# Folding the values into the output weights for four heads of the last sequence instead of sixteen, with a new front and a new order

### What is the reference?

```python
x = _layernorm(x + mixer(x))          # rmsnorm, conv, silu, projections, scan in chunks, head mix, gate
def xattn(queries, keys, values, ...):
    Q = (queries @ Wq + bq)           # per head, 8 wide
    K = (keys @ Wk + bk)
    V = (values @ Wv + bv)
    scores = einsum('bhqe,bhke->bhqk', Q, K) / sqrt(8)
    top_vals, top_idx = jax.lax.top_k(scores, 32)     # of 128 keys
    scores = full(-inf).at[..., top_idx].set(top_vals)
    A = softmax(scores, axis=-1)
    context = einsum('bhqk,bhke->bhqe', A, V)
    return context.reshape(B, L, 128) @ Wo + bo
x = _layernorm(x + xattn(x, ctx, ctx, ...))
x = _layernorm(x + ffn(x))            # fixed_quant, 128 -> 512 -> relu -> 128
```

### What was edited?

`times_v` uses V times Wo only for heads 12 to 15 of sequence 3 (units 30 and 31). Units 24 to 29 are treated as those of the other sequences: values with a column of ones, then copy, inversion, normalisation, transposition and Wo over 96 rows, added into the same bank. `sum_of_top` remains for units 30 and 31. The zeros of `qT` are set by VectorE ahead of the list instead of by GpSimd; the table `vec` is loaded from ScalarE's queue, ahead of its table load, instead of SyncE's; two steps of the chunk decay go. A new step `idle` puts 56 matmuls without use among the units; `pad` has 25 instead of 43, `warm` 72 instead of 56. ORDER is new throughout; its beginning and end are shown.

```diff
 LAST_SEQ = SB - 1
-FIRST_FOLDED = LAST_SEQ * NG
+FOLDED = UNITS - KG // HG
+OWN = H - KG
 K = 4
 CHUNK = 32
 NCH = S // CHUNK
...
-TAIL_FROM = 8
-PAD = (1, 8, 2, 3, 3, 2, 2, 1, 3, 1, 1, 3, 1, 3, 1, 8,)
+WARM = (8, 1, 2, 2, 3, 6, 7, 5, 3, 2, 3, 18, 3, 9,)
+TAIL_FROM = 10
+IDLE = (9, 12, 5, 2, 6, 1, 3, 4, 1, 3, 3, 2, 5,)
+PAD = (9, 4, 2, 2, 2, 6,)
...
 ORDER = [(step, int(n)) for step, n in (each.split(".") for each in """
-    warm.0 xs_turn.0 setup_idents.0 squares.0 rms.0 xs.0 setup_keys.0 setup.0 xn.0 conv.0 warm.1 ctx_turn.0 warm.2
-    wqc.0 conv_exp.0 x_turn.0 ctxT_copy.0 conv_cap.0 conv_sigmoid.0 setup_mix.0 warm.3 project_dt.0 wqc_copy.0
-    silu.0 dt_exp.0 project_kv.0 project_values.0 k_copy_low.0 dt_cap.0 project_gate.0 rope.0 softplus.0 xT_copy.0
-    warm.4 kw.0 rope_sum.0 cum.0 gate_exp.0 vin.0 bias.0 squares.1 cap_cum.0 kw_copy.0 chunk_cum.0 decay.0
-    gate_cap.0 rms.1 chunk_decay.0 warm.5 mk.0 decays.0 xs.1 ctx_turn.1 state.0 chunk_exps.0 bias_copy.0
-    setup_marks.0 seed.0 mk_copy.0 ctxT_copy.1 warm.6 xs_turn.1 carry_cum.0 carry.0 gate_sigmoid.0 raw_start.0 xn.1
...
-    out_sum.0 neg_max.30 turn_gaps.30 neg_max.31 top.126 exps.29 out_mean.0 signs.30 weigh.30 top.127 last_exps.31
-    rank.30 xq_turn.1 times_v.29 barred.30 probs.31 sum_of_top.30 xqT_copy.1 sum_of_top.31 pad.15 bar_rest.30
-    ffn_residual.1 exps.30 hidden.1 h_round.1 times_v.30 probs_turn.31 probs_turn.32 exps.31 clip_hidden.1 exps.32
-    out_spread.0 warm.8 times_v.31 times_v.32 hidden_bias.2 attn_sum.2 out_rstd.0 attn_rstd.2 out_offset.0 x2.2
-    out.0 clip_x2.2 relu.1 warm.9 xq_turn.2 xqT_copy.2 warm.10 ffn_out.1 hidden.2 out_sum.1 ffn_residual.2
-    clip_hidden.2 out_mean.1 out_spread.1 out_rstd.1 warm.11 ffn_out.2 out_offset.1 out.1 out_sum.2 out_rstd.2 out.2
+    xs.0 setup_idents.0 squares.0 rms.0 setup.0 warm.0 x_turn.0 warm.1 xs_turn.0 xn.0 conv.0 warm.2 ctx_turn.0
+    warm.3 wqc.0 warm.4 project_kv.0 conv_exp.0 ctxT_copy.0 conv_cap.0 xT_copy.0 setup_keys.0 conv_sigmoid.0 warm.5
+    project_dt.0 setup_marks.0 k_copy_low.0 silu.0 dt_exp.0 project_values.0 bias.0 wqc_copy.0 dt_cap.0 rope.0 kw.0
+    softplus.0 bias_copy.0 cum.0 mixer_residual.0 rope_sum.0 project_gate.0 kw_copy.0 vin.0 cap_cum.0 squares.1
+    decay.0 gate_exp.0 chunk_cum.0 chunk_decay.0 decays.0 gate_cap.0 warm.6 ctx_turn.1 mk.0 state.0 chunk_exps.0
+    setup_mix.0 rms.1 seed.0 mk_copy.0 xs.1 carry_cum.0 gate_sigmoid.0 carry.0 warm.7 raw_start.0 setup_wo.0
...
+    weigh.29 top.122 rank.29 x2.1 times_v.28 barred.29 top.123 clip_x2.1 top.124 neg_max.30 x2_round.1 idle.11
+    bar_rest.29 exps.29 neg_max.31 gaps.30 sum_of_top.30 top.125 idle.12 times_v.29 falls.30 xq_turn.1 turn_gaps.30
+    ctx_copy.3 top.126 hidden_bias.1 inverse.3 on_turn.2 signs.30 normalise.3 top.127 last_exps.31 rank.30 weigh.30
+    oT_copy.2 probs.31 xqT_copy.1 attn_out.2 barred.30 bar_rest.30 sum_of_top.31 ffn_residual.1 hidden.1 exps.30
+    times_v.30 h_round.1 probs_turn.31 probs_turn.32 exps.31 clip_hidden.1 exps.32 warm.10 times_v.31 times_v.32
+    hidden_bias.2 warm.11 xq_turn.2 attn_sum.2 attn_rstd.2 relu.1 x2.2 clip_x2.2 ffn_out.1 xqT_copy.2 out_sum.1
+    warm.12 hidden.2 ffn_residual.2 out_mean.1 clip_hidden.2 out_spread.1 out_rstd.1 out_offset.1 warm.13 ffn_out.2
+    out.1 out_sum.2 out_rstd.2 out.2
...
-        ATTN_BANK = (ps_e, ps_b, ps_ctx)
-        HIDDEN_BANKS = ((ps_b, ps_c), (ps_e,), (ps_scores,))
+        ATTN_BANK = (ps_e, ps_b, ps_e)
+        HIDDEN_BANKS = ((ps_b, ps_c), (ps_b,), (ps_scores,))
...
-        vwo, wo_part = sb("vwo", [P, H, D]), sb("wo_part", [P, QUADRANTS, D])
-        top_exps, sums, log_sums = sb("top_exps", [P, HG, TOPK]), sb("sums", [P, NG, HG]), sb("log_sums", [P, NG, HG])
+        vwo, wo_part = sb("vwo", [P, KG, D]), sb("wo_part", [P, D])
+        top_exps = sb("top_exps", [P, HG, TOPK])
+        sums, log_sums = (sb(n, [P, UNITS - FOLDED, HG]) for n in ("sums", "log_sums"))
...
+        def own_heads(b):
+
+            return H if b < LAST_SEQ else OWN
...
-            sp.dma_start(vec[:, :], early[:, :]).then_inc(q["early_loaded"], 16)
...
             def chunk_decay(self, g):
 
                 which = MIXER_GROUPS[g]
-                r, cdv = crows(which), by_seq(cd, which)
                 self.e.wait_ge(*m[g].at("cdr_ready"))
-                self.st.done(self.e.tensor_scalar(cd[:, r], cdr[:, r], 80.0, None, ALU.min))
-                self.st.wait()
-                self.st.done(self.e.tensor_tensor(by_seq(cm, which), cdv,
-                                                  cdv[:, :, 0:1].broadcast_to([P, len(which), NCH]), ALU.subtract))
-                self.st.wait()
-                self.st.done(self.e.tensor_scalar(cn[:, r], cm[:, r], 20.0, None, ALU.min))
+                self.e.wait_ge(q["masks_set"], 1)
+                self.st.done(self.e.tensor_scalar(by_seq(cn, which)[:, :, 1:], by_seq(cdr, which)[:, :, 1:], 20.0, None,
+                                                  ALU.min))
                 self.st.wait()
...
             def setup_mix(_):
 
-                st.done(g_.memset(qT[:, :, :, :], 0.0))
-                st.wait()
+                g_.wait_ge(q["dve_steps"], 1)
...
             def setup_wo(_):
 
-                st.done(g_.memset(wo_part[:, :, :], 0.0))
+                st.done(g_.memset(wo_part[:, :], 0.0))
                 g_.wait_ge(q["setup_done"], 1)
                 g_.wait_ge(q["w_loaded"], 16)
                 st.wait()
-                for n in range(QUADRANTS):
-                    rows = slice(32 * n, 32 * n + 32)
-                    st.done(g_.tensor_copy(wo_part[rows, n, :], wo_sb[rows, :]))
+                rows = slice(DH * OWN, P)
+                st.done(g_.tensor_copy(wo_part[rows, :], wo_sb[rows, :]))
                 st.wait()
                 g_.nop().then_inc(q["setup_done"], 1)
...
             def neg_max(u):
-                if u < FIRST_FOLDED:
+                if u < FOLDED:
                     return
...
             def normalise(b):
+                n = own_heads(b)
                 g_.wait_ge(q["rden_ready"], b + 1)
-                g_.tensor_tensor(on[:, b, :, :], ctxo[:, b % 2, :, 0:DH],
-                                 rden[:, b % 2, :].unsqueeze(2).broadcast_to([P, H, DH]), ALU.mult)\
+                g_.tensor_tensor(on[:, b, 0:n, :], ctxo[:, b % 2, 0:n, 0:DH],
+                                 rden[:, b % 2, 0:n].unsqueeze(2).broadcast_to([P, n, DH]), ALU.mult)\
                     .then_inc(q["on_ready"], 1)
...
+            def padding():
+
+                st.done(v.memset(qT[:, :, :, :], 0.0))
...
             def v_attn_copy(g):
-                own = [b for b in MIXER_GROUPS[g] if b != LAST_SEQ]
+                which = MIXER_GROUPS[g]
                 if g == 0:
                     a.wait_ge(q["first_v_made"], 1)
-                ins = copy(vaug[:, part(own), :, 0:DH],
-                           wide(KEYS_BANK[g], own, AT[g]).rearrange("p (b h d) -> p b h d", h=H, d=DH))
-                if own != list(MIXER_GROUPS[g]):
-
-                    for j in range(KG):
-                        ins = copy(vmaskT[:, j, :], KEYS_BANK[g][:, token(len(own), AT[g])],
-                                   bias=bvmask[:, j:j + 1], scale=keymask[:, j:j + 1])
-                ins.then_inc(m[g].sem("v_ready"), 1)
-
-            def fold_copy(n):
-                a.wait_ge(q["fold_ready"], n + 1)
-                copy(vwo[:, KG * n:KG * (n + 1), :], KEYS_BANK[-1][:, :].rearrange("p (h d) -> p h d", d=D))\
+                copy(vaug[:, part(which), :, 0:DH],
+                     wide(KEYS_BANK[g], which, AT[g]).rearrange("p (b h d) -> p b h d", h=H, d=DH))\
+                    .then_inc(m[g].sem("v_ready"), 1)
+
+            def vT_copy(_):
+
+                a.wait_ge(q["fold_ready"], 1)
+                for j in range(KG):
+                    ins = copy(vmaskT[:, j, :], KEYS_BANK[-1][:, token(0)], bias=bvmask[:, j:j + 1],
+                               scale=keymask[:, j:j + 1])
+                ins.then_inc(q["fold_copied"], 1)
+
+            def fold_copy(_):
+                a.wait_ge(q["fold_ready"], 2)
+                copy(vwo[:, :, :], KEYS_BANK[-1][:, :].rearrange("p (h d) -> p h d", d=D))\
                     .then_inc(q["fold_copied"], 1)
...
             def ctx_copy(b):
-                a.wait_ge(q["pv_done"], NG * (b + 1))
+                n = own_heads(b)
+                a.wait_ge(q["pv_done"], min(NG * (b + 1), FOLDED))
                 wait(a, q["on_ready"], b - 1)
-                copy(ctxo[:, b % 2, :, :], ps_ctx[:, 0:H * (DH + 1)].rearrange("p (h d) -> p h d", h=H))\
+                copy(ctxo[:, b % 2, 0:n, :], ps_ctx[:, 0:n * (DH + 1)].rearrange("p (h d) -> p h d", h=n))\
                     .then_inc(q["ctx_copied"], 1)
 
             def inverse(b):
 
+                n = own_heads(b)
                 a.wait_ge(q["ctx_copied"], b + 1)
-                st.done(a.activation(log_den[:, b % 2, :], ctxo[:, b % 2, :, DH], ACT.Ln))
```

(109 more changed lines are left out.)

80 lines of the change are left out of this document (24 added, 56 removed).

### What does the profiler show before the change?

How to read it: one execution, slowest core, us unless ns; L and a number is a source line. 1 busy time by engine, 2 the same in 40 slices (tenths; PEclk the granted TensorE clock), 3 DMA queues, 4 the chain that set the end, 5 groups by cost and what they waited for, 6 DMA issues and landing times.

```text
span 139.7 us, 3358 instructions; the slowest of 8 cores (136.8 to 139.7 us)
## 1 busy us (share of the span) xinstructions
PE 121.2 (87%) x836; PEld 94.8 (68%) x836; DVE 117.3 (84%) x697; ACT 115.3 (83%) x390; POOL 93.0 (67%) x192
## 2 busy tenths in 40 slices
PE   6597777999987989979897999999899989889990
PEld 3574565867764889846684868796677779767750
DVE  0548588999999999899998999999999999962342
ACT  5066887899889998669999577988999999999872
POOL 7989558679969849979798448363653975450410
PEclk9999997799999999999999599999999999999998
DMA  2981000000000000000000000000000000000011
GB/s 53 213 240 63 2 5 0 5 0 0 0 2 0 5 0 2 0 0 7 0 0 0 0 5 5 2 0 0 5 2 0 0 0 7 0 0 2 5 38 38
DMA packets 3069, 2.46 MB, mean 18 GB/s; under 512 B 229, under 2 KB 2794, under 8 KB 3050
## 3 DMA queue, kind: packets, MB, share of 16 engines
q1 hardware_dynamic: 3050, 2.25, 6.2%
HBM read 1.99 MB, written 0.26 MB: 16 GB/s over the span
## 4 chain that ended last, share of the span: by engine, by line
PE 31%; DVE 26%; ACT 24%; issue 8%; POOL 5%; DMA 2%; SPq 0%; ACTq 0%; POOLq 0%; DVEq 0%
DVE top L842 10%; DVE rest L862 10%; PE ps_probsT L1449 9%; PE ps_scores L1449 6%; PE ps_d L1449 4%; PE ps_rank L1449 3%; PE ps_ctx L1449 3%; ACT top_exps L1281 3%; DMA vec<-in_early 2%; ACT signT L1294 2%; ACT qT L1040 2%; PE ps_rank L1680 2%; ACT barredT L1303 2%; DVE cum L929 1%; ACT prT L1320 1%
## 5 line engine op out<-in xcount | busy, mean ns | idle before, releaser
L842 DVE MAX8 top<-rest 128x8 f32<-128x128 f32 x192 | 45.7, 280 | 0.0
L862 DVE MATCH_REPLACE8 rest<-top,rest 128x128 f32<-128x128 f32 x130 | 34.8, 276 | 0.0
L784 POOL TENSOR_TENSOR fall<-sc_sb,top 128x256 f32<-128x256 f32 x31 | 19.0, 617 | 5.9 <-PE ps_probsT L1449 4.1
L1449 PE MATMUL ps_scores<-kmaskT,qT 128*128 128x256 f32 x62 | 20.7, 416 | 2.6 <-ACT sc_sb L1040 2.0
L774 POOL TENSOR_TENSOR gap<-sc_sb,top 128x256 f32<-128x256 f32 x31 | 19.0, 617 | 4.7 <-PE ps_rank L1680 3.9
L1449 PE MATMUL ps_probsT<-ident_sb,fall 128*128 128x128 f32 x124 | 19.7, 283 | 0.0
L1449 PE MATMUL ps_probsT<-half,zeros 128*128 128x256 bf16 x74 | 15.9, 274 | 4.1 <-ACT prT L1320 3.5
L1449 PEld LDWEIGHTS ps_probsT<-ident_sb,fall 128*128 128x128 f32 x124 | 17.0, 198 | 1.0 <-issue 0.3
L1303 ACT ACTIVATE barredT<-ps_rank,cst 128x256 bf16<-128x256 f32 x31 | 14.6, 471 | 3.5 <-PE ps_rank L1449 2.8
L862 DVE MATCH_REPLACE8 rest<-top,sc_sb 128x128 f32<-128x128 f32 x64 | 17.1, 275 | 0.0
L842 DVE MAX8 top<-sc_sb 128x8 f32<-128x128 f32 x64 | 15.1, 277 | 1.1 <-ACT sc_sb L1040 1.1
(11 more groups left out here) (342 smaller groups left out, 299.4 us busy)
## 6 DMA issues: line engine op xcount, KB each, us to landing
w_sb<-in_w SPq DMA_DIRECT2D x2, 256.0 KB
wts<-in_weights SPq DMA_DIRECT2D x2, 192.0 KB, 4.3
...
```

Source lines behind the costliest of these rows:

```text
L784: g_.tensor_tensor(fall[:, u % MARKS, :, :], sc_sb[:, s, :, :], top[:, s, :, 0:1].broadcast_to([P, HG, S]), ALU.subtract)\
L842: ins = v.max(top[:, s, j, 8 * r:8 * r + 8], left(j))
L862: ins = v.match_replace(rest[:, u % RESTS, j, :], top[:, s, j, 8 * r:8 * r + 8], left(j), TAKEN)
L1449: return t.matmul(out_, lhsT, rhs, start=start, stop=stop)
```

### What were the times without the change?

| what | before |
|---|---|
| time, three runs: median, lowest, highest | 140.86, 140.56, 142.45 us |
| the profiled execution: its time | 141.53 us |
| its span on the slowest core (core 2) | 139.7 us |
| spans of the eight cores | 136.8 to 139.7 us |
| mean granted TensorE clock, by core | 0.971 (core 2) to 1.000 |
| busy on core 2: PE, DVE, ACT, POOL | 121.2, 117.3, 115.3, 93.0 us |
| first MAX8 starts, last MATCH_REPLACE8 starts (DVE) | 18.86, 124.19 us |
| DVE cap and shift of the chunk decay (`cd`, `cm`), start to start, sequence 0 | 13.28 to 13.67 us |
| DVE idle in 0:20 and 20:120 | 9.9 and 1.8 us |
| DVE, a clamp of the same size as `dtm` (`zm`, L483, 128x128) | 0.25 us |

### What did the forecast say?

The prediction took VectorE's top-32 rounds to bound the kernel from 18.9 to 124.5 us. Front 2.0, middle 0.4 and tail 1.8 us, together 4.2 off 140.86, made 136.7; it gave 136.9 us, range 134.9 to 139.4.

### Faster or slower?

Change in run time: -3.3%.

Run in turn with the kernel before, the changed kernel took 137.11 us (median of 4 runs, 136.46 to 137.42) against 141.49 us (140.56 to 142.45). The ratio is 0.9674, with a 95% interval of 0.9621 to 0.9727: 3.3% faster (the two medians alone give 0.969).

What follows compares the result with a forecast made beforehand.

Steps and rivals of the forecast that it cites:

- The front: Ahead of VectorE's first top-32 round: earlier `xs`, a shorter clamp `dtm` and dropped chunk-decay steps save 2.0 us.
- The term for dropping two steps of the chunk decay: Ahead of the first round: the cap and shift of the chunk decay go, saving 0.39 us by the table.
- the load of `vec`: Ahead of the first round: issued first on ScalarE's queue, `vec`, for which `xs` waits, lands about 0.4 us earlier.
- the freed clamp: Ahead of the first round: `dtm` no longer ends with GpSimd's 1.80 us memset of `qT`, saving 1.2 us.
- The middle: Between 20 and 120 us: relieving GpSimd and ScalarE wins back 0.4 us of VectorE's 1.8 us idle time.
- The end: Behind the last round: less `sum_of_top` work shortens VectorE's 3.9 us of waits for ScalarE; 1.8 us counted.
- The strongest way to the other side: Late units: added matmuls cost TensorE about 4.6 us, twelve heads' chain delays probabilities; about 143 us. Over 2% slower: 0.04.

### Why was the prediction right, and where it was not?

The time fell by 3.3%, to 137.11 us, for 136.9 predicted; that the number came so near is in part luck, as two misses cancelled. **The main cause is in three parts of like size, and one of them was not in the sum**: an earlier front (1.2 us), a shorter end behind VectorE's last top-32 round (1.6 us), most of it from less ScalarE work, and TensorE's clock, held by matmuls without use (about 1.4 us on the slowest core). Put alone into the kernel before, 27 of them brought 1.4% (139.07 us, ratio 0.9859); taken out of the changed kernel, its 56 cost 2.9 us (140.02 us). The front's two moves alone brought 0.7% (140.53 us, ratio 0.9929), leaving out six row sums 0.7% (140.26 us, 0.9931); all three together 2.5% (137.66 us, 0.9752).

**The front, 2.0 us predicted, 1.2 measured (1.4 between the slowest cores).** The mechanism was right: the clamp `dtm` stood behind GpSimd's memset, 1.50 us became 0.23 us, and with memset and load moved alone the first top-32 round started at 17.83 instead of 18.87 us on a core with its clock. The Trainium skill, GPSIMD Engine Reference, section Key points, says that GpSimd shares its SBUF interfaces with VectorE and contends with VectorE's instructions in a two-port mode or with two SBUF inputs; by that rule such a clamp may be held up, and the trace agrees (1.50 against 0.23 us). The term for dropping two steps of the chunk decay, 0.4 us, held: from the start of the scan `cum` to that of the scan `fin` it is 1.85 us in the changed kernel and 2.24 us with memset and load moved alone. Over-counted were the other two terms, the load of `vec` (0.4 us) and the freed clamp (1.2 us): together they brought 0.8 us on a core with its clock. The load of `vec` landed earlier, but that of `x_sb`, now in flight beside it, 0.7 us later (that the one slowed the other is argued, as the load was never moved alone), so that ScalarE's first work on `x_sb` began at 3.17 instead of 2.55 us. So `xs` waited for `rms` and started only 0.28 us earlier; in the new order TensorE turned `x_sb` ahead of `xs`, and by the next step (`z`, 5.93 against 5.79 us) the lead was gone. And the 1.50 us of the clamp were those of the slowest core: on the core with its clock it had started later and taken 1.12 us, so that about 0.8 us was to be had.

**The middle, 0.4 us predicted: this step failed.** It took the 1.8 us that VectorE idled between 20 and 120 us on the slowest core for waits that a lighter ScalarE and GpSimd would shorten. On cores that kept their clock it idled 0.5 us there, and the stretch from the first to the last round was 104.0 us before and 104.2 us after. The slowest core's was 105.3 us, and its TensorE had run at 0.57 of the full clock at 22 to 26 us. Of the kernel before and of the two with one thing moved or left out, every core with a fall of the clock there took 104.8 to 105.5 us, and every core without an early fall 103.9 to 104.0; with 27 matmuls without use in the kernel before all eight took 103.9 to 104.0 us. The rest of the idle time was the clock's, not the load's.

**The end, 1.8 us predicted, 1.6 measured.** VectorE's waits for ScalarE behind the last round shrank from 0.92 and 1.49 us to 0 and 0.85 us on cores with their clock. ScalarE's row sums were part of the brake, but the sizes behind the estimate were loose. It took a wait of 2.41 us for ScalarE's load, of which 1.5 us went with the slowest core's clock (0.92 us on cores that kept theirs). Leaving six row sums out of the kernel before gave 1.1 us only, as the second wait did not follow. Putting their ScalarE work back into the changed kernel lengthened what follows the last round by 5.8 us: 4.4 us of it was the wait for ScalarE, for 5.2 us of work, and the rest came with a fall of TensorE's clock. The changed kernel had filled ScalarE again with outputs that earlier stood behind the last round (busy 11.60 of 12 us at 110 to 122 us, before 11.71). The second wait goes with the order: one row sum that stood between ScalarE's `ex` and the last sum now stands ahead of `ex`. With front, idle matmuls and left-out sums together in the old order that wait was still 1.40 us, which is the 0.6 us by which that kernel stayed behind; the move was not run alone.

**The strongest way to the other side failed in its sign.** It priced the idle matmuls at 4.6 us of TensorE's time. They lie where TensorE waits: with them its busy time at 30 to 40 us is 8.27 of 10 us, without them 5.98. Without them the clock then fell to half on four of eight cores, and just behind the last round on all eight, and the kernel lost 2.9 us; a core that kept its clock up to there took 104.2 us for its rounds with and without them. The Trainium skill, TensorE: Matmul & The Clock Gate, section "What's actually happening", says that the throttled state is the default and that activity releases it; by that rule matmuls without use can pay, and the trace agrees (0.50 at 40 to 45 us without them, 1.00 with them, on the same core). It also put the twelve heads' chain of about 2 us behind unit 29: ScalarE's copy and inversion for them took 0.7 us ahead of `ex`, and `ex` still came without a wait.

The total came out near the forecast because two misses cancelled: about 1.5 us too much for front, middle and end (4.2 counted, 2.7 measured), and about 1.4 us of clock not counted (the slowest core stood 2.8 us above those with their clock before, 136.9 to 139.7, and 1.4 us after, 134.2 to 135.6).
